# Rounding and ternarising with ScalarE Sign: an adaLN block with a BitLinear FFN on eight cores

**Trace summary.** How to read it: one execution, slowest core, us unless ns; L and a number is a source line. 1 busy time by engine, 2 the same in 40 slices (tenths; PEclk the granted TensorE clock), 3 DMA queues, 4 the chain that set the end, 5 groups by cost and what they waited for, 6 DMA issues and landing times.

```text
span 8250.6 us, 51810 instructions; the slowest of 8 cores (8220.9 to 8250.6 us)
## 1 busy us (share of the span) xinstructions
PE 3458.8 (42%) x12512; PEld 1327.3 (16%) x12512; DVE 3764.2 (46%) x5792; ACT 1250.2 (15%) x1963; POOL 51.7 (1%) x100
## 2 busy tenths in 40 slices
PE   2426656567673500066666665011111111145554
PEld 0102222122231100022222222000000000011211
DVE  3152211122131158844444444777777777732222
ACT  0044444644431120001000110000000000000000
POOL 0000000000000000000000000000000000000000
PEclk8757777677796755588888887555555555567777
DMA  9804544544302320022332232000000000034433
GB/s 155 147 16 130 141 125 145 166 139 139 90 16 82 87 62 0 0 81 93 101 94 92 93 97 67 26 25 25 23 26 24 23 26 24 23 100 122 119 120 117
DMA packets 391015, 655.95 MB, mean 80 GB/s; under 512 B 44547, under 2 KB 192006, under 8 KB 386560
## 3 DMA queue, kind: packets, MB, share of 16 engines
q1 hardware_dynamic: 376896, 560.35, 22.4%
q0 software_dynamic: 13824, 92.28, 6.5%
HBM read 693.97 MB, written 50.51 MB: 90 GB/s over the span
## 4 chain that ended last, share of the span: by engine, by line
DVE 43%; DMA 19%; PE 13%; issue 11%; ACT 7%; SPq 5%; DVEq 2%; ACTq 0%; POOLq 0%
DMA wfl<-w 11%; DVE sm L1304 9%; DVE tmpb L1301 5%; PE ps L1368 4%; PE ps L617 3%; DMA mring<-wmod 2%; ACT esb L757 2%; DVE sm L1072 2%; DVE ternB L1129 2%; DVE ternA L1123 2%; DVEq L74 2%; PE ps L854 2%; DVE ternA L1346 1%; SPq L1100 1%; DVE tmpb L1069 1%
## 5 line engine op out<-in xcount | busy, mean ns | idle before, releaser
L1368 PE MATMUL ps<-q3c,ternA 128*128 128x512 bf16 x2048 | 736.2, 533 | 2361.0 <-DVE ternA L1346 2360.4
L1146 PE MATMUL ps<-q,ternA 128*128 128x512 bf16 x2048 | 575.7, 451 | 511.2 <-DVE ternB L1129 511.2
L1304 DVE TENSOR_TENSOR sm<-sm,tmpb 128x512 f32<-128x512 f32 x1024 | 708.9, 692 | 109.2 <-DVE tmpb L1301 3.2
L1368 PEld LDWEIGHTS ps<-q3c,ternA 128*128 128x128 bf16 x2048 | 245.1, 126 | 2852.1 <-issue 2788.1
L1340 DVE TENSOR_SCALAR terntmp<-wfl,wsc 128x512 f32<-128x512 f32 x256 | 124.4, 486 | 817.6 <-DMA wfl<-w 817.5
L1301 DVE TENSOR_SCALAR tmpb<-sm 128x512 f32<-128x512 f32 x1024 | 437.1, 427 | 111.7 <-DVE sm L1304 3.7
L1385 ACT ACTIVATE kraw<-ps,modv 128x512 f32<-128x512 f32 x32 | 22.0, 687 | 3065.7 <-PE ps L1368 2980.1
L1157 PE MATMUL ps<-q,ternB 128*128 128x512 bf16 x2048 | 452.5, 379 | 0.0
L746 PE MATMUL ps<-qsb,ksb 128*128 128x512 bf16 x512 | 267.9, 536 | 339.2 <-ACT esb L757 252.2
L771 DVE COPY rows<-ps 1x512 f32<-1x512 f32 x32 | 21.7, 679 | 842.7 <-PE ps L736 741.9
L757 ACT ACTIVATE esb<-ps,consts 128x512 bf16<-128x512 f32 x512 | 351.8, 687 | 130.8 <-PE ps L746 85.9
(11 more groups left out here) (201 smaller groups left out, 3966.1 us busy)
## 6 DMA issues: line engine op xcount, KB each, us to landing
wfl<-w SPq DMA_DIRECT2D x1024, 256.0 KB, 4.6
rbc<-w SPq DMA_DIRECT2D x256, 256.0 KB, 3.9
wfl<-w SPq DMA_DIRECT2D x512, 128.0 KB, 2.4
mring<-wmod POOLq DMA_DIRECT2D x24, 2048.0 KB, 18.0
q3c<-q3s SPq DMA_DIRECT2D x384, 128.0 KB, 2.2
xst<-x2s SPq DMA_DIRECT2D x32, 512.0 KB, 3.8
hs<-hch SPq DMA_DIRECT2D x128, 128.0 KB, 1.8
hch<-hs SPq DMA_DIRECT2D x128, 128.0 KB, 2.2
```

Source lines behind the costliest of these rows:

```text
L1146: e.matmul((psU0 if th == 0 else psU1)[:, 0:512], tA[:, kc * 128:(kc + 1) * 128], q12[:, kc * OWN + th * 512: kc * OWN + (th + 1) * 512], ...
L1304: st("vector", lambda e, tb=tb, bb=bb: e.tensor_tensor(out=tb, in0=tb, in1=bb, op=ALU.subtract))
L1368: tsl=tsl: e.matmul(psx[:, 0:512], tsl[:, di * 128:(di + 1) * 128], qsl[:, th * 512:(th + 1) * 512], start=(k3 == 0), stop=(k3 == NFC - 1)),
```

**Old kernel.**

- time, median of 3: 8258.84 us (8246.17 to 8269.42)
- profiled execution: 8252.2 us
- its span, slowest core: 8250.6 us
- VectorE busy: 3764.2 us (46%)
- TensorE matmul busy: 3458.8 us (42%)
- ScalarE busy: 1250.2 us (15%)
- ladder, w3 stage: L1304 subtract, 128x512, x1024: 708.9 us, 692 ns each
- ladder, w3 stage: L1301 compare, 128x512, x1024: 437.1 us, 427 ns each
- ternary, w3 stage: L1340 and L1346, 128x512, x256: 486 and 752 ns each
- ternary, w1/w2: L1123 and L1129, 128x2048, x64: 150.5 us, 2.35 us each
- chain that ended last: DVE 43%, DMA 19%, PE 13%, issue 11%, ACT 7%

**Reference program.**

```python
def activation_quant(x):      # per token
    scale = 127.0 / clip(max(abs(x), axis=-1), 1e-5, None)
    return clip(round(x * scale), -128, 127) / scale
def weight_quant(w):          # ternary, one scale for the matrix
    scale = 1.0 / clip(mean(abs(w)), 1e-5, None)
    return clip(round(w * scale), -1, 1) / scale
def bitlinear(x, w):
    return einsum('bsi,oi->bso', activation_quant(rmsnorm(x)), weight_quant(w))
...
h = layernorm(x) * (1 + ca) + sa
x = x + ga * attention(h, wq, wk, wv, wo)          # 16 heads of 128, T = 2048
h = layernorm(x) * (1 + cb) + sb
h = silu(bitlinear(h, w1)) * bitlinear(h, w2)      # w1, w2: 8192 x 2048
x = x + gb * bitlinear(h, w3)                      # w3: 2048 x 8192
```

**Modification.** A helper emits both halves of a chunk as two interleaved chains. Each bit is a Sign on ScalarE (of u + 0.5) and one VectorE operation that subtracts half the bit times the sign; the add of 128.5 at either end goes. The ternary becomes the sum of two Signs (of w - t and w + t) on ScalarE, added by VectorE, so it holds -2, 0 or 2, and the scales are halved. The next load into a weight buffer waits for ScalarE's second Sign instead of for the VectorE operation.

```diff
+    sgntmp = K.sb("sgntmp", [128, 2048], F32, KB(151))
...
+    def emit_ladder(chains):
+        vws = []
+        for ch in chains:
+            vws.append(st("vector", lambda e, ch=ch: e.tensor_tensor(
+                out=ch["ta"], in0=ch["src"], in1=ch["cq"], op=ALU.mult),
+                waits=ch.get("mw", [])))
+        sws = [0] * len(chains)
+        for i, k in enumerate((128.0, 64.0, 32.0, 16.0, 8.0, 4.0, 2.0, 1.0)):
+            for j, ch in enumerate(chains):
+                src_u = ch["ta"] if i == 0 else ch["tb"]
+                sws[j] = st("scalar", lambda e, ch=ch, src_u=src_u: e.activation(
+                    out=ch["bb"], in_=src_u, func=AF.Sign, bias=consts[:, 8:9]),
+                    waits=[(sVE, vws[j])])
+            for j, ch in enumerate(chains):
+                src_u = ch["ta"] if i == 0 else ch["tb"]
+                vws[j] = st("vector", lambda e, ch=ch, src_u=src_u, k=k:
+                            e.scalar_tensor_tensor(
+                    out=ch["tb"], in0=ch["bb"], scalar=-(k / 2.0), in1=src_u,
+                    op0=ALU.mult, op1=ALU.add),
+                    waits=[(sSE, sws[j])])
+        last = 0
+        for ch in chains:
+            st("vector", lambda e, ch=ch: e.tensor_tensor(
+                out=ch["ta"], in0=ch["ta"], in1=ch["tb"], op=ALU.subtract))
+            last = st("vector", lambda e, ch=ch: e.tensor_scalar_add(
+                out=ch["dst"], in0=ch["ta"], scalar1=-0.5))
+        return last
...
-            st("vector", lambda e, ta=ta, tb=tb: e.tensor_scalar_add(
-                out=tb, in0=ta, scalar1=128.5))
-            for kk in (128.0, 64.0, 32.0, 16.0, 8.0, 4.0, 2.0, 1.0):
-                st("vector", lambda e, tb=tb, bb=bb, kk=kk: e.tensor_scalar(
-                    out=bb, in0=tb, scalar1=kk, scalar2=kk,
-                    op0=ALU.is_ge, op1=ALU.mult))
-                st("vector", lambda e, tb=tb, bb=bb: e.tensor_tensor(
-                    out=tb, in0=tb, in1=bb, op=ALU.subtract))
...
+        w_q12 = emit_ladder(chains)
...
-               waits=([(sVE, w_tern.get(dc2 - 2, 0))] if cc == 0 else []),
+               waits=([(sSE, w_ternse.get(dc2 - 2, 0))] if cc == 0 else []),
...
-        st("vector", lambda e, wslc1=wslc1: e.tensor_scalar(
-            out=terntmp[:, :], in0=wslc1[:, :], scalar1=wsc[:, 0:1], scalar2=-1.0,
-            op0=ALU.is_ge, op1=ALU.add),
-           waits=[(sW, w_wld), (sVE, w_negt)] +
-                 ([(sMM, w_f1mm.get(dc2 - 2, 0))] if dc2 >= 2 else
-                  [(sDBG2, sDBG2.n)]))
-        st("vector", lambda e, wslc1=wslc1, tA=tA: e.scalar_tensor_tensor(
-            out=tA[:, :], in0=wslc1[:, :], scalar=wsc[:, 6:7], in1=terntmp[:, :],
-            op0=ALU.is_gt, op1=ALU.add))
...
+        st("scalar", lambda e, wslc1=wslc1: e.activation(
+            out=terntmp[:, :], in_=wslc1[:, :], func=AF.Sign, bias=wsc[:, 6:7]),
+           waits=[(sW, w_wld), (sVE, w_negt), (sVE, w_tern.get(dc2 - 1, 0))] +
+                 ([(sDBG2, sDBG2.n)] if dc2 < 2 else []))
+        st("scalar", lambda e, wslc1=wslc1: e.activation(
+            out=sgntmp[:, :], in_=wslc1[:, :], func=AF.Sign, bias=wsc[:, 0:1]))
+        wta = st("vector", lambda e, tA=tA: e.tensor_tensor(
+            out=tA[:, :], in0=terntmp[:, :], in1=sgntmp[:, :], op=ALU.add),
+            waits=[(sSE, sSE.n), (sMM, w_f1mm.get(dc2 - 2, 0))])
+        st("scalar", lambda e, wslc2=wslc2: e.activation(
+            out=terntmp[:, :], in_=wslc2[:, :], func=AF.Sign, bias=wsc[:, 7:8]),
+           waits=[(sVE, wta)])
+        w_ternse[dc2] = st("scalar", lambda e, wslc2=wslc2: e.activation(
+            out=sgntmp[:, :], in_=wslc2[:, :], func=AF.Sign, bias=wsc[:, 1:2]))
+        w_tern[dc2] = st("vector", lambda e, tB=tB: e.tensor_tensor(
+            out=tB[:, :], in0=terntmp[:, :], in1=sgntmp[:, :], op=ALU.add),
+            waits=[(sSE, w_ternse[dc2])])
...
-            st("vector", lambda e, wslc=wslc: e.tensor_scalar(
-                out=terntmp[:, 0:512], in0=wslc[:, 0:512], scalar1=wsc[:, 2:3],
-                scalar2=-1.0, op0=ALU.is_ge, op1=ALU.add),
-               waits=[(sW, w_w3), (sMM, w_f3.get(("mm", k3 - 2), 0))] +
...
+            st("scalar", lambda e, wslc=wslc: e.activation(
+                out=terntmp[:, 0:512], in_=wslc[:, 0:512], func=AF.Sign,
+                bias=wsc[:, 6:7]),
+               waits=[(sW, w_w3), (sVE, w_f3.get(("tern", k3 - 1), 0))] +
...
+            w_f3[("ternse", k3)] = st("scalar", lambda e, wslc=wslc: e.activation(
+                out=sgntmp[:, 0:512], in_=wslc[:, 0:512], func=AF.Sign,
+                bias=wsc[:, 2:3]))
+            w_f3[("tern", k3)] = st("vector", lambda e, tsl=tsl: e.tensor_tensor(
+                out=tsl, in0=terntmp[:, 0:512], in1=sgntmp[:, 0:512], op=ALU.add),
+                waits=[(sSE, w_f3[("ternse", k3)]),
+                       (sMM, w_f3.get(("mm", k3 - 2), 0))])
```

More of the change, by code:

```diff
@@ L129, in build @@
     modv = K.sb("modv", [128, 128], F32, KB(16))
-    consts = K.sb("consts", [128, 8], F32, KB(16.5))
+    consts = K.sb("consts", [128, 16], F32, KB(16.5))
     accw = K.sb("accw", [128, 132], F32, KB(16.6875))
@@ L246, in _consts @@
         e.memset(consts[:, 3:4], 1e-6)
+        e.memset(consts[:, 8:9], 0.5)
         e.memset(tab[:, 1:2], 10000.0)
@@ L1032, in build @@
     w_cq = st("vector", lambda e: e.tensor_scalar_mul(out=rr2, in0=rr2, scalar1=127.0))
-    st("vector", lambda e: e.tensor_scalar(out=rr1, in0=rr0, scalar1=1.0 / 127.0,
+    st("vector", lambda e: e.tensor_scalar(out=rr1, in0=rr0, scalar1=0.5 / 127.0,
                                            scalar2=wsc[0:1, 3:4],
@@ L1036, in build @@
     w_du1 = sVE.n
-    st("vector", lambda e: e.tensor_scalar(out=rr0, in0=rr0, scalar1=1.0 / 127.0,
+    st("vector", lambda e: e.tensor_scalar(out=rr0, in0=rr0, scalar1=0.5 / 127.0,
                                            scalar2=wsc[0:1, 4:5],
@@ L1055, in build @@
     for dc in range(NKC):
+        chains = []
         for th in range(2):
[L1057 to L1065, removed]
-            st("vector", lambda e, ta=ta, tb=tb: e.tensor_scalar_add(
-                out=tb, in0=ta, scalar1=128.5))
-            for kk in (128.0, 64.0, 32.0, 16.0, 8.0, 4.0, 2.0, 1.0):
-                st("vector", lambda e, tb=tb, bb=bb, kk=kk: e.tensor_scalar(
-                    out=bb, in0=tb, scalar1=kk, scalar2=kk,
-                    op0=ALU.is_ge, op1=ALU.mult))
-                st("vector", lambda e, tb=tb, bb=bb: e.tensor_tensor(
-                    out=tb, in0=tb, in1=bb, op=ALU.subtract))
[L1074 to L1079, removed]
+            chains.append(dict(
+                src=h2sb[:, dc * OWN + th * 512: dc * OWN + (th + 1) * 512],
+                cq=maxac[:, th * 512:(th + 1) * 512],
+                ta=rbc[:, th * 512:(th + 1) * 512],
+                tb=sm2[:, th * 512:(th + 1) * 512],
+                bb=tmpb[:, th * 512:(th + 1) * 512],
+                dst=q12[:, dc * OWN + th * 512: dc * OWN + (th + 1) * 512],
+                mw=([wbCQ, wbD1] if (dc == 0 and th == 0) else [])))
+        w_q12 = emit_ladder(chains)
     if "d_q12" in DBG:
@@ L1090, in build @@
     w_tern = {}
+    w_ternse = {}
     w_hspill = {}
@@ L1249, in build @@
     w_cq3 = st("vector", lambda e: e.tensor_scalar_mul(out=rr1, in0=rr1, scalar1=127.0))
-    st("vector", lambda e: e.tensor_scalar(out=rr2, in0=rr2, scalar1=1.0 / 127.0,
+    st("vector", lambda e: e.tensor_scalar(out=rr2, in0=rr2, scalar1=0.5 / 127.0,
                                            scalar2=wsc[0:1, 5:6],
@@ L1258, in build @@
     w_negt3 = st("vector", lambda e: e.tensor_scalar_mul(out=wsc[:, 6:7],
-                                                         in0=wsc[:, 2:3], scalar1=-1.0))
+                                                         in0=wsc[:, 2:3], scalar1=-1.0),
+                 waits=[(sSE, w_ternse[NFC - 1])])
     w_f3 = {}
@@ L1283, in build @@
                 w_hr = sHRp.n
+                chains = []
                 for th in range(2):
[L1285 to L1312, removed]
+                    chains.append(dict(
+                        src=hsl2[:, th * 512:(th + 1) * 512],
+                        cq=cq3b[:, th * 512:(th + 1) * 512],
+                        ta=rbc[:, th * 512:(th + 1) * 512],
+                        tb=sm2[:, th * 512:(th + 1) * 512],
+                        bb=tmpb[:, th * 512:(th + 1) * 512],
+                        dst=qsl[:, th * 512:(th + 1) * 512],
+                        mw=[(sHRp, w_hr)] +
+                           ([wbC3, wbD3] if k3 == 0 and th == 0 else []) +
+                           ([(sMM, w_f3.get(("mm", k3 - 2), 0)),
+                             (sQS[k3 % 2], w_q3sp.get(k3 - 2, 0))]
+                            if th == 0 else [])))
@@ L1313, in build @@
+                w_f3[("lad", k3)] = emit_ladder(chains)
                 sQSp = sQS[k3 % 2]
@@ L1335, in build @@
                     in_=w3_d[dgq, k3][:, cc * 256:(cc + 1) * 256]),
```

(2 more changed lines are left out.)

**Effect.** The kernel now needs 2.4% less time.

The changed kernel takes 8058.55 us (median of 8 runs, 8035.85 to 8093.65), the kernel before 8261.07 us (8 runs, 8246.15 to 8274.13): a ratio of 0.9762, 95% interval 0.9742 to 0.9782, so 2.4% faster, about 200 us.

The account below looks back on a forecast made before the run. VectorE was taken to set the pace in the w3 stage's first pass. Rounding -720 us, w1/w2 ternary +350, w3 ternary +80 and +115 sum to -175 us: 8090 us predicted, between 7940 and 8260 us.

Parts of the forecast that it names:

- A bit of two chains lasts 1.75 us, a chunk 18.5 us: Both int8 roundings: one bit of two interleaved chains falls from 2.66 to 1.75 us, saving 720 us over 64 and 16 steps.
- The gain comes from the second chain running in the first one's waits: Both roundings: two interleaved chains share each bit between ScalarE and VectorE, hand-overs about 0.17 us each way, 1.75 us a bit.
- The w1/w2 tile gets 5.5 us longer: w1/w2 stage: four Signs and two adds in one chain, 13.3 us against 7.6 us of ternary, +350 us over 63 tiles.
- The w3 ternary costs +80 us in the first pass and +115 us in the others: w3 stage: a ternary of 1.35 us becomes 2.6 us; in the other three passes two steps share one loop.
- The other side: w1/w2 table loads add 164 us, bits at 2.0 us add 160 us: 8400 us; slower by over 0.3% had chance 0.14.

**Why the prediction was right.**

Forecast were 8090 us and a gain of about 175 us; measured were 8058.55 us and about 200 us, inside the range of 7940 to 8260 us. That range reaches up to the time of the kernel before, so the time by itself says little; the terms were measured one by one. The main cause is the interleaved split of the rounding ladder over ScalarE and VectorE: with the new rounding alone, and the ternary left on VectorE, the kernel took 7559.46 us against 8299.13 us before on the same chip (ratio 0.9111). The ternary on ScalarE takes some 530 us of that gain back, so the change is faster without its second half. Stage lengths below are of core 1.

- *A bit of two chains lasts 1.75 us, a chunk 18.5 us, so 9 us are saved on each of 80 chunks, 720 us.* A chunk is 128 features by 1024 tokens, and its two halves are the two chains. The mechanism held. A bit took 1.73 us: Sign 0.72 us, VectorE operation 0.69 us, and hand-overs of 0.17 us to VectorE and 0.15 us back. A chunk took 18.3 us. With the new rounding alone the first rounding fell from 447.8 to 294.6 us and the first pass from 2087.7 to 1487.4 us, 753 us together, 9.4 us a chunk; the term was small by 33 us. By the timelines some 7.4 us of the 9.4 are the bits (16 of 1.33 us before, 8 of 1.73 us after) and some 2.1 us the four adds of 128.5 that fall away, 0.53 us each. This share is an estimate; no run separates the two.
- *The gain comes from the second chain running in the first one's waits.* Shown: with the chains emitted in turn, and the same instructions, a bit of one chain still takes 1.73 us, a chunk 13.9 us longer than interleaved, and the kernel 9261.67 us, slower than before although VectorE does the same reduced work.
- *The w1/w2 tile gets 5.5 us longer, +350 us, because the ternary is one chain of Signs and adds over shared temporaries.* Measured 329 us, 5.2 us for each of 63 tiles. A kernel with temporaries of its own for the w2 tile shortened this stage by 147.5 us and ran at 0.9571 of before instead of 0.9762, so the sharing alone is worth nearly half of the loss; the rest is four Signs of 2.0 us and one add where VectorE needed 7.6 us.
- *The w3 ternary costs +80 us in the first pass and +115 us in the others.* By the difference between the change and the new rounding alone, 65 us and 143 us. In the other passes the way from the first ternary operation to the matmul grew by 1.11 us a pair of steps (1.60 to 2.71), 107 us over 96 pairs. The cause of the remaining 36 us stays open. The matmuls there were busy for 542 us instead of 511, at a mean granted clock of 0.71 instead of 0.75; but in the kernel with temporaries of its own for the w2 tile they were busy for 570 us at 0.67, and these passes took 1124.3 us, no longer than the change's 1125.2, which speaks against the slower matmuls as the cause.
- *The other side: Sign and Silu in different activation tables, two loads of 1.28 us per tile, and a bit at 2.0 us.* Neither happened. A bit took 1.73 us, and ScalarE's groups of the changed kernel (core 1) hold one such load on the Silu line for all 64 tiles, in which four Signs, two Silus and two Squares alternate:

```profile
L1197 ACT ACT_TABLE_LOAD x1 | 1.3, 1283 | 6.1 <-DVE rbc L1190 6.1
```

The whole kernel has seven table loads, as many as before, although it has 2048 more Signs. The Trainium skill, "ScalarE: Activation LUTs", section "Table sets: the hidden batching unit", says that cheap functions such as relu, copy, identity and abs are in every set; it does not name Sign among them. In this trace Sign ran in turn with Silu without a load, as a function of that kind would.

Seen as a whole the forecast of -175 us was a gain of 720 less 545 us of loss, and core 1 showed 753 less 532 (324 + 65 + 143, against the new rounding alone). The errors of the terms were 15 to 33 us each and did not need to cancel.

**What to carry to other kernels.**

Splitting a dependent chain between two engines paid here only because a second independent chain filled the waits: a step of one chain costs both operations and both hand-overs (1.73 us here), which is worse than the 1.33 us of two operations on one engine, and two interleaved chains get through in the time of one. Before work is moved to an idle engine, look whether the result is awaited: in the weight stages it stood between a load's landing and the matmul or epilogue, so longer operations on an idle ScalarE cost time although VectorE's busy time fell. A temporary that two tiles share can join two short chains into a long one; a second pair of buffers was worth 2.3 us a tile here.

**What the runs showed of the hardware.**

A Sign with a per-partition bias from SBUF took 722 ns at 512 columns and 2002 ns at 2048 columns, a Silu without one 629 ns at 512. The Trainium skill, "ScalarE: Activation LUTs", section "What ACT_TABLE_LOAD costs", gives an activation with such a bias about 280 ns and 0.833 ns per column, of which the operand is about 93 ns: estimates of 707 and 1986 ns by it, which the trace exceeds by 15 to 16 ns, with 93 ns between the two forms at 512 columns. In the rounding VectorE started 0.17 us after the end of the Sign that it waited for, and ScalarE 0.15 us after the end of VectorE's operation; before the add of the w3 ternary, which waits for TensorE as well, it was 0.23 us.
